# Moving weight sums and the second normalisation off VectorE in an attention and expert kernel

## What was changed

ScalarE makes the absolute values of an expert's weights in three pieces, each with a running sum (`accum_out`), earlier in the body than the signs. VectorE no longer reduces them; it makes both scales, thresholds the second weight without the scale, and does so in one body instead of two. ScalarE multiplies the second weight by its scale (`scale_w2`). GpSimd computes the variance term and normalises the residual rows (`normalise2`), between its power operation and the scatter of the chunk before.

```diff
@@ -522,10 +522,19 @@
 
             def scale2(c, k):
 
+                pool.wait_ge(st2_chain, c * 4 + 4)
+                nc.gpsimd.tensor_scalar(w2var[:, :], mv2[:, :, 1], 1.0 + LN_EPS, LN_EPS * LN_EPS, ALU.mult, ALU.add).then_inc(stats2_done, 1)
                 pool.wait_ge(stats2_done, c + 1)
                 if k >= 1:
                     pool.wait_ge(n2_done, c * 2)
                 nc.gpsimd.tensor_tensor(rstd2[:, :], w2var[:, :], minus_half[:, :], ALU.pow).then_inc(rstd2_done, 1)
+
+            def normalise2(c, r):
+
+                pool.wait_ge(rstd2_done, c + 1)
+                for i in range(2):
+                    nc.gpsimd.tensor_scalar(rows[:, r, i, 0:D], rows[:, r, i, D:2 * D], mv2[:, i, 0:1], rstd2[:, i:i + 1],
+                                            ALU.subtract, ALU.mult).then_inc(n2_done, 1)
 
             def add_seen(c, k):
 
...
@@ -552,6 +561,7 @@
                 if k == 0:
                     pool.wait_ge(region_cleared, EXPERTS * 16)
                 pool.wait_ge(row_done, c + 1)
+                pool.wait_ge(n2_done, (c + 1) * 2)
                 pool.wait_ge(token_done, c + 1)
                 carry_waits(pool)
                 for i in range(2):
...
@@ -570,6 +580,7 @@
                                             ALU.add).then_inc(res_ready, 1)
                 if has(k - 1):
                     scale2(c - 1, k - 1)
+                    normalise2(c - 1, 1 - r)
                 if has(k - 2):
                     number_tokens(c - 2, r, k - 2)
                     scatter(c - 2, r, k - 2)
...
@@ -721,6 +732,7 @@
 
                 j = e % 2
                 pe.wait_ge(w_rows_done, e + 1)
+                pe.wait_ge(w2_scaled, e + 1)
                 for n in range(2):
                     tr(bank[:, FE:FE + FE // 2].bitcast(BF16)[:, n * P:(n + 1) * P], w1_rows[:, j, n * P:(n + 1) * P], identb[:, :])
                 for n in range(2):
...
@@ -928,13 +940,26 @@
                     act.wait_ge(q_proj, c - 1)
                 fn(xT[:, r, :], M0[:, 0:CH], ACT.Copy).then_inc(xT_ready, 1)
 
-            def abs_and_sign(e):
-
+            def abs_and_sums(e):
+
+                j = e % 2
                 act.wait_ge(ffn_w_loaded[e], 16)
                 if e >= 2:
                     act.wait_ge(w_rows_done, e - 1)
-                fn(w_abs[:, e % 2].rearrange("p a b -> p (a b)"), w_in[:, e].rearrange("p a b -> p (a b)"), ACT.Abs, scale=2.0)
+                for n, (m, a, b) in enumerate(((0, 0, P), (0, P, FE), (1, 0, FE))):
+                    fn(w_abs[:, j, m, a:b], w_in[:, e, m, a:b], ACT.Abs, scale=2.0, accum_out=w_sum[:, j, n:n + 1])
+
+            def signs(e):
+
                 fn(w_sign[:, e % 2].rearrange("p a b -> p (a b)"), w_in[:, e].rearrange("p a b -> p (a b)"), ACT.Sign).then_inc(w_abs_done, 1)
+
+            def scale_w2(e):
+
+                j = e % 2
+                act.wait_ge(w_rows_done, e + 1)
+                if e >= 2:
+                    act.wait_ge(w_turned, e - 1)
+                fn(w2_rows[:, j, :], w2_signs[:, j, :], ACT.Copy, scale=s2[:, j:j + 1]).then_inc(w2_scaled, 1)
 
             def keep_weights(e, bank):
 
...
@@ -994,7 +1019,8 @@
             q_hi(0, 0, 0)
             k_hi(1, 1, 1)
             keep_xT(1, 1, 1)
-            abs_and_sign(0)
+            abs_and_sums(0)
+            signs(0)
             q_hi(1, 1, 1)
             k_hi(2, 0, 2)
             keep_xT(2, 0, 2)
...
@@ -1002,12 +1028,15 @@
             keep_v(0, 0, 0)
             act.wait_ge(xn_ready, 3)
             normalise(3, 1, 3)
+            scale_w2(0)
             keep_weights(0, ST[0])
             keep_negmaxT(0, 0, 0)
 
             def body(c, r, k):
                 if has(k + 3):
                     keep_xT(c + 3, 1 - r, k + 3)
+                if k + 2 in LATER:
+                    abs_and_sums(LATER[k + 2])
                 if has(k + 1):
                     keep_v(c + 1, 1 - r, k + 1)
                 if has(k + 3):
...
@@ -1022,6 +1051,8 @@
                     exponentials(c * 2, 0, 2 * k, 0)
                 if has(k + 3):
                     k_hi(c + 3, 1 - r, k + 3)
+                if k == NCH + 1:
+                    scale_w2(BLOCKS - 1)
                 if has(k - 2):
                     act.wait_ge(shifted_done, c - 1)
                     fn(expo[:], shifted[:], ACT.Exp).then_inc(expo_done, 1)
...
@@ -1036,9 +1067,12 @@
                 if k in LATER:
                     keep_weights(LATER[k], AV)
                 if k + 2 in LATER:
-                    abs_and_sign(LATER[k + 2])
+                    signs(LATER[k + 2])
+                if k + 1 in LATER:
+                    scale_w2(LATER[k + 1])
                 if k == NCH - 1:
-                    abs_and_sign(BLOCKS - 1)
+                    abs_and_sums(BLOCKS - 1)
+                    signs(BLOCKS - 1)
                 if has(k):
                     exponentials(c * 2 + 1, 1, 2 * k + 1, 1)
                     exponentials(c * 2 + 1, 1, 2 * k + 1, 0)
...
@@ -1185,24 +1219,11 @@
 
             def aggregate2(c, k):
                 if k >= 1:
-                    dve.wait_ge(rstd2_done, c)
+                    dve.wait_ge(n2_done, c * 2)
                 for i in range(2):
                     dve.wait_ge(st2_chain, c * 4 + 1 + i)
                     carry_waits(dve)
                     v.bn_aggr(mv2[:, i, :], stats2[:, i, :]).then_inc(st2_chain, 1)
-
-            def variance2(c):
-                dve.wait_ge(st2_chain, c * 4 + 4)
-                v.tensor_scalar(w2var[:, :], mv2[:, :, 1], 1.0 + LN_EPS, LN_EPS * LN_EPS, ALU.mult, ALU.add).then_inc(stats2_done, 1)
-
-
-
-            def normalise2(c, r):
-
-                dve.wait_ge(rstd2_done, c + 1)
-                for i in range(2):
-                    v.tensor_scalar(rows[:, r, i, 0:D], rows[:, r, i, D:2 * D], mv2[:, i, 0:1], rstd2[:, i:i + 1],
-                                    ALU.subtract, ALU.mult).then_inc(n2_done, 1)
 
             lg = M2[:, 0:2 * EXPERTS].rearrange("p (a b) -> p a b", a=2)
             wide = lambda a: a.unsqueeze(2).to_broadcast([P, 2, EXPERTS])
...
@@ -1255,32 +1276,21 @@
 
 
 
-            def quantise1(e):
+            def quantise(e):
 
                 j = e % 2
                 dve.wait_ge(w_abs_done, e + 1)
                 if e >= 2:
                     dve.wait_ge(w_turned, e - 1)
-                v.tensor_reduce(w_sum[:, j, :], w_abs[:, j].rearrange("p l (c f) -> p (l c) f", f=P), X, ALU.add).then_inc(chain, 1)
-                dve.wait_ge(chain, n[0] + 1)
-                v.tensor_scalar(s1[:, 2 * e:2 * e + 2], w_sum[:, j, 0:2], 0.5 / D, 1e-5, ALU.mult, ALU.max).then_inc(chain, 1)
-                dve.wait_ge(chain, n[0] + 2)
+                v.tensor_scalar(s1[:, 2 * e:2 * e + 2], w_sum[:, j, 0:2], 0.5 / D, 1e-5, ALU.mult, ALU.max)
+                v.tensor_scalar(s2[:, j:j + 1], w_sum[:, j, 2:3], 0.5 / FE, 1e-5, ALU.mult, ALU.max).then_inc(chain, 1)
+                n[0] += 1
+                dve.wait_ge(chain, n[0])
                 for c in range(2):
                     v.scalar_tensor_tensor(w1_rows[:, j, c * P:(c + 1) * P], w_abs[:, j, 0, c * P:(c + 1) * P], s1[:, 2 * e + c:2 * e + c + 1],
                                            w_sign[:, j, 0, c * P:(c + 1) * P], ALU.is_gt, ALU.mult)
-                n[0] += 2
-
-            def quantise2(e):
-
-                j = e % 2
-                v.tensor_tensor(w2_sum[:, j:j + 1], w_sum[:, j, 2:3], w_sum[:, j, 3:4], ALU.add).then_inc(chain, 1)
-                dve.wait_ge(chain, n[0] + 1)
-                v.tensor_scalar(s2[:, j:j + 1], w2_sum[:, j:j + 1], 0.5 / FE, 1e-5, ALU.mult, ALU.max).then_inc(chain, 1)
-                dve.wait_ge(chain, n[0] + 2)
-                v.tensor_scalar(w2_over[:, j, :], w_abs[:, j, 1, :], s2[:, j:j + 1], s2[:, j:j + 1], ALU.is_gt, ALU.mult).then_inc(chain, 1)
-                dve.wait_ge(chain, n[0] + 3)
-                v.tensor_tensor(w2_rows[:, j, :], w2_over[:, j, :], w_sign[:, j, 1, :], ALU.mult).then_inc(w_rows_done, 1)
-                n[0] += 3
+                v.scalar_tensor_tensor(w2_signs[:, j, :], w_abs[:, j, 1, :], s2[:, j:j + 1], w_sign[:, j, 1, :],
+                                       ALU.is_gt, ALU.mult).then_inc(w_rows_done, 1)
 
             def normalise(c, r, k):
 
...
@@ -1308,14 +1318,12 @@
             x_stats(3, 1, 3)
             k_lo(2, 0)
             q_lo(2, 0)
-            quantise1(0)
-            quantise2(0)
+            quantise(0)
             for half in range(2):
                 maxima(0, 0, 0, half)
 
             def body(c, r, k):
                 if k == NCH:
-                    normalise2(c - 2, r)
                     denominators(c * 2 - 1)
                     dve.wait_ge(attn_turned, c - 2)
                     divide(c * 2 - 1, 1 - r, 1)
...
@@ -1327,16 +1335,13 @@
                     residual(c - 1, 1 - r, k - 1)
                     moments2(c - 1, 1 - r)
                     aggregate2(c - 1, k - 1)
-                    variance2(c - 1)
```

(17 more changed lines are left out.)

## The computation

```python
x = x + attention(layernorm(x), ctx)          # 4096 tokens of 128, 16 heads, windows of 64
# feed-forward
h = (x - mu) / sqrt(var + LN_EPS) * gamma + beta
def bit_quant(W):
    scale = clip(mean(abs(W), axis=-1), 1e-05, None)
    return clip(round(W / scale), -1, 1) * scale
shared = silu(h @ sw1.T) @ sw2.T
probs = softmax(h @ router_w.T); top_idx = argmax(probs)
x = x + shared + max(probs) * expert[top_idx](h)
```

## Baseline

| what | us |
|---|---|
| time, median of 3 runs | 274.11 (274.08 to 274.75) |
| the profiled execution, its own time | 273.67 |
| its span | 271.9 |
| TensorE busy | 225.3 |
| VectorE busy | 199.7 |
| ScalarE busy | 168.9 |
| GpSimd busy | 124.8 |
| VectorE residual sums start (L1177) | 98.90, 108.77, 118.24 |
| GpSimd sum of 128x256 (L569), one | 0.724 |

### One profiled run, no edit

How to read it: one execution, slowest core, us unless ns; L and a number is a source line. 1 busy time by engine, 2 the same in 40 slices (tenths; PEclk the granted TensorE clock), 3 DMA queues, 4 the chain that set the end, 5 groups by cost and what they waited for, 6 DMA issues and landing times.

```text
span 271.9 us, 9971 instructions
## 1 busy us (share of the span) xinstructions
PE 225.3 (83%) x3342; PEld 192.0 (71%) x3342; DVE 199.7 (73%) x782; ACT 168.9 (62%) x428; POOL 124.8 (46%) x205
## 2 busy tenths in 40 slices
PE   7458999999999999999999988763049999999930
PEld 5335777878878878878878877642039999999920
DVE  5785779998998989998988889638924655665630
ACT  3434687786777777777686574711329877887700
POOL 6581202455545535534542543454201666755771
PEclk9955999999999999999999999975559999999995
DMA  6469775876767667765655820111234444434100
GB/s 222 136 146 276 183 227 142 215 204 185 165 158 214 150 155 213 172 139 148 170 119 155 190 69 22 43 39 39 64 98 114 129 129 131 140 111 138 43 38 0
DMA packets 66561, 36.93 MB, mean 136 GB/s; under 512 B 37438, under 2 KB 60098, under 8 KB 66512
## 3 DMA queue, kind: packets, MB, share of 16 engines
q1 hardware_dynamic: 63728, 29.94, 43.5%
q0 software_dynamic: 2784, 6.37, 6.5%
HBM read 20.47 MB, written 16.27 MB: 135 GB/s over the span
## 4 chain that ended last, share of the span: by engine, by line
PE 51%; DVE 13%; issue 10%; ACT 8%; DMA 6%; POOL 4%; POOLq 1%; DVEq 0%; SPq 0%; ACTq 0%
PE bank L892 10%; PE bank L671 8%; DMA rows_by_expert<-rows,dest 4%; PE bank L634 4%; PE bank L608 3%; PE bank L874 3%; PE bank L879 3%; PE bank L613 3%; ACT e_t L978 3%; PE bank L654 3%; PE bank L658 3%; DVE negmax L1157 2%; PE bank L702 2%; POOL out L585 2%; PE bank L621 2%
## 5 line engine op out<-in xcount | busy, mean ns | idle before, releaser
L585 POOL DMA_INDIRECT out<-o_rows,o_idx x39 | 38.3, 983 | 33.7 <-DVE o_idx L1471 24.1
L978 ACT ACTIVATE e_t<-bank,lne 128x512 f32<-128x512 f32 x64 | 42.2, 687 | 8.3 <-PE bank L658 8.2
L1157 DVE TENSOR_REDUCE negmax<-bank 128x8 bf16<-128x512 f32 x64 | 41.6, 682 | 1.9 <-PE bank L634 1.6
L558 POOL DMA_INDIRECT rows_by_expert<-rows,dest x32 | 32.1, 1005 | 21.2 <-POOL rows L546 12.9
L671 PE MATMUL bank<-v_t,e_t 128*64 128x18 f32 x1024 | 35.3, 212 | 6.4 <-ACT e_t L978 6.2
L892 PE MATMUL bank<-t,g 128*128 128x128 f32 (+1 forms) x312 | 39.0, 278 | 0.0
L671 PEld LDWEIGHTS bank<-v_t,e_t 128*64 128x64 f32 x1024 | 32.7, 138 | 8.5 <-issue 5.8
L892 PEld LDWEIGHTS bank<-t,g 128*128 128x128 f32 x312 | 36.3, 192 | 0.0
L654 PE MATMUL bank<-negmaxT,sel 128*128 128x128 bf16 x256 | 34.7, 221 | 0.0
L658 PE MATMUL bank<-q_t,k_t 128*128 128x64 f16 x512 | 34.7, 194 | 0.0
L658 PEld LDWEIGHTS bank<-q_t,k_t 128*128 128x128 f16 x512 | 31.5, 99 | 2.0 <-issue 0.3
(11 more groups left out here) (163 smaller groups left out, 536.4 us busy)
## 6 DMA issues: line engine op xcount, KB each, us to landing
qk_terms<-qk_hl SPq DMA_DIRECT2D x64, 128.0 KB, 2.3
in_rows<-rows_by_expert SPq DMA_DIRECT2D x39, 130.0 KB
q_t<-qk_terms SPq DMA_DIRECT2D x16, 256.0 KB
k_t<-qk_terms SPq DMA_DIRECT2D x64, 64.0 KB
w_in<-in_ffn SPq DMA_DIRECT2D x9, 256.0 KB, 3.7
rows_by_expert<-zeros SPq DMA_DIRECT2D x8, 130.0 KB, 2.1
x_all<-in_x SPq DMA_DIRECT2D x4, 256.0 KB, 3.8
c_t<-in_ctx SPq DMA_DIRECT2D x4, 256.0 KB, 3.6
```

The costliest lines, as they stand in the source:

```text
L558: nc.gpsimd.indirect_dma_start(by_expert, bass.IndirectOffsetOnAxis(ap=dest[:, r, i:i + 1], axis=0), rows[:, r, i, :], None).then_inc(scat ...
L585: nc.gpsimd.indirect_dma_start(out, bass.IndirectOffsetOnAxis(ap=o_idx[:, r, i:i + 1], axis=0), o_rows[:, r, i, :], None, bounds_check=TOK ...
L978: fn(e_t[:, i, hh].rearrange("p a b c -> p (a b c)"), ST[hh][:, :], ACT.Exp, bias=lne_col, scale=SCALE).then_inc(e_done[hh], 1)
L1157: v.tensor_reduce(negmax[:, i, 8 * hh:8 * hh + 8], A[hh][:, :].rearrange("p (a b) -> p a b", b=S), X, ALU.max, negate=True).then_inc(max_d ...
```

## Expected

The prediction took the circle over GpSimd's work and the scatter's landing as the limit: about +1 us in the bodies, +1.6 in last bodies and drain, -0.7 at the start, sum about +1.8, giving 275.9 us (271.5 to 279.0).

## Measured

The edit cost 15.7% of the run time.

The changed kernel takes 321.12 us, the median of 10 runs (316.18 to 327.77), and the kernel before 275.5 us in 10 runs (274.08 to 277.98). The ratio is 1.1573, with a 95% interval of 1.1505 to 1.164. Some runs of a kernel are over a per cent slower than its fastest, and the ratios leave such runs out, so they differ a little from the quotients of the medians (here 1.166). The profiled execution has a span of 316.3 us against 271.9.

A forecast was written before the change was run, and what follows sets the result against it.

The forecast's parts named there:

- ScalarE has room for its 1 us per weight block: In ScalarE's body: the added 1 us per weight block fits, and waits before the attention product shrink a little.
- The freed VectorE: In the chunk bodies: VectorE loses some 1.3 us, but nearly full TensorE allows at most about 0.3 us a body.
- GpSimd's new work: Ahead of the scatter: 0.9 us, from variance 0.2 and two normalisations 0.35 to 0.45 each, less VectorE's variance.
- the forecast circle: Residual sum over GpSimd and scatter landing to next residual: 9.4 to 10.7 us, adding 0 to 0.2 a body.
- The start: At the kernel's start: quantising taken from VectorE gives back perhaps 0.7 us.
- The last bodies and the drain: Lighter bodies already waiting for the landing, and the drain: 0.9, 0.3 and 0.4 us on top, about +1.6 us.

## Review

### Why the prediction was wrong

I forecast 275.9 us (271.5 to 279.0): VectorE's gain would be lost to a new limit, a circle from one residual sum over GpSimd's work and the landing of the scatter to the next residual sum. (A circle is the chain of work from an operation to the same operation for the next chunk; a body can't be shorter.) The kernel takes 321.12 us, against 275.5 before, and its ratio of 1.1573 is a loss of about 43 us. The direction was right, the main cause was missed.

- **The main cause is that ScalarE now asks for the weights before their load has landed.** The change puts the absolute values of a further expert at the head of ScalarE's body. The load is issued at the end of the body before, behind nine other DMA issues: in one body ScalarE was ready at 102.22 us, the load was issued at 103.68 and ScalarE went on at 106.70. Before, the absolute values stood late in the body, 7.4 us behind the issue, and no wait for the load is in the trace. This happens in six bodies, 25.5 us in all. With only that load issued ahead of the stores the kernel takes 283.9 us (1.023 of the kernel before, 1.0105 to 1.0354); with only the early place of the absolute values put into the kernel before, that one takes 312.29 us against 278.33, a ratio of about 1.11. The place is enough to make most of the loss, and the load's order enough to take most of it away.
- **The step that failed** was "ScalarE has room for its 1 us per weight block". I compared ScalarE's busy time with the length of a body and never asked when the input of the moved operation is there. The busy time was right and of no use: ScalarE is busy for 15.14 us of 20 before, and the added work is about the 1 us forecast (1.09 us for the absolute values with their sums, where one operation took 0.63, and 0.49 for the scale of the second weight). But each engine keeps its fixed order, and an instruction that waits holds up all behind it. Here that is the copy of v, which doesn't need the weights; in the body just described it started at 107.70 us, behind the absolute values. TensorE waited 23.6 us for it in all.
- **The wait costs more than its length.** Behind each of the six idle times TensorE ran at half its clock, for 3 us or for 8 and more (in one, 0.51 granted over 9.00 us in which it was busy for 9.00), and the six bodies are 38.9 us longer although the waits are 25.5. With TensorE kept at work by matmuls of no use in these idle times, the clock fell behind the first of them only, it stayed at 1.00 from 80 to 200 us, and the time was 307.23 us (1.1105 against 1.1573). So the clock is worth about 13 of the 43 us, by the intervals 8 to 18.
- **The freed VectorE** was said to be worth at most 0.3 us a body, and lost to another limit. That it is worth little fits, as far as it was tested: with the load issued ahead and both the variance and the normalisation back on VectorE, the rest of the change runs at 1.0024 (0.997 to 1.0077), with TensorE 19.27 us busy of 20. In the twelve bodies from the second residual sum to the fourteenth it took 0.2 us less a body than the kernel before (114.6 us against 116.8).
- **GpSimd's new work was mis-sized.** I put it at 0.9 us, with 0.35 to 0.45 us for a normalisation, from a sum of another shape on the same engine (0.724 us for 128x256). One takes 0.79 us, and the stretch from the power operation to the second scatter grew from 3.07 to 4.85 us; the variance ahead of it takes 0.3 us on GpSimd, counted to the start of the power operation, where it took 0.17 on VectorE. That is about 1.9 us, not 0.9. With 1.9 the forecast circle of 9.4 to 10.7 us would have been 10.4 to 11.7, an estimate, against a body of 9.7. With this move alone in the kernel before, the twelve middle bodies took 10.5 us each and the kernel 288.96 us (1.0416, 1.0304 to 1.0528), where I had counted about 2.6 us, 1 in the bodies and 1.6 in the last ones and the drain.
- **The circle was only partly the one named.** I had it run over the landing of the scatter. With this move alone, the residual sum does wait more often for the landing (6.2 us against 2.0 in the kernel before), but in the stretch read the chain that ended last goes through GpSimd's own order: `x_res`, variance, power, normalisations, scatters, the next chunk's scale, `x_res` again, 9.73 and 10.62 us a turn against a body of 9.7. GpSimd is busy in two thirds of that time only; its work is long in series, not in sum.
- **In the changed kernel this second cause is mostly hidden.** Its six bodies without a wait take 60.2 us against 59.9 before. It comes out when the first is mended: 1.023 with the load ahead, 1.0024 when the normalisation is put back on VectorE as well. Why that is less than the 1.0416 of the move alone was not tested.
- The start was forecast 0.7 us shorter and was 0.8 shorter. The last bodies and the drain were forecast at 1.6 us more; the last two bodies took 2.6 us more and the time behind them 3.4. The weight part alone, with the load ahead and without GpSimd's part, has 2.6 of the latter too (91.1 us against 88.5), in the expert layers with a mean clock of 0.92 against 0.95. Why was not tested, and it may be no effect of the change: the ten runs of the kernel before span 3.9 us (274.08 to 277.98).

### What to carry to other kernels

When an operation moves to an earlier place in an engine's order, look up when each of its inputs arrives, the DMA issues first, and what stands behind it in the order; its duration and the engine's busy share say nothing of that. Where a change opens an idle time of several us on TensorE, look at the granted clock behind it and count on more than its length; here it fell behind each of six. For a helper engine, add up the closed circle from its first result that others need to the next such result, with its waits, and compare that with the body; it can be full at two thirds busy.

### What the runs showed of the hardware

- Behind some 3 to 4 us with almost no matmul TensorE's granted clock was 0.51 over 9 us, in one body; behind two of the six such idle times it was 0.50 for 3 us only. With matmuls put in that time it stayed at 1.00. The Trainium skill, "TensorE: Matmul & The Clock Gate", section What's actually happening, has the granted clock depend on how busy the engine has been; these two traces agree, 0.51 behind the idle time and 1.00 where it was filled.
- A running sum on ScalarE is not free: each brought an instruction of 186 ns that reads it. It overlaps the operation in part: three pieces with sums kept ScalarE busy for 1.09 us a block (6.55 us over six blocks) where one undivided operation took 0.63.
- The same normalisation of 128x128, with one tensor input and two per-partition operands, took 0.79 us on GpSimd and 0.34 on VectorE, a factor of 2.3. The Trainium skill, "GPSIMD Engine Reference", section 4.1 Engine selection, has two-input elementwise work about twice as slow on GpSimd and one-input work at roughly line rate; for this one-input operation the trace doesn't agree, and the measurement decides.
